# A linear-attention tile turned by a transfer: y token-major, moments from PSUM, other fillers

### What does this kernel compute?

```
def layer(x):                                   # x: (1, 16384, 1024) float32
    x = x + attn(layernorm(x))
    return x + ffn(layernorm(x))

def attn(x):                                    # 16 heads of 64
    q, k, v = heads(x @ Wq.T), heads(x @ Wk.T), heads(x @ Wv.T)
    a = sigmoid(heads(x @ Wg.T))
    h = a_t[..., None] * h + k_t[..., None] * v_t[..., None, :]   # for each token t
    y_t = einsum('bhd,bhde->bhe', q_t, h)
    return (layernorm(y) * gamma + beta) @ Wo.T

def ffn(x):                                     # hidden 3072, int32 weights / 127
    return (silu(x @ wg.T) * (x @ wu.T)) @ wd.T
```

### What does the change do?

y is now made token-major: in B the masked products and the queries are the weights, and bank `p_b[hp]` holds the heads of one parity for the 128 tokens. ScalarE copies it to `s_y`, VectorE takes its moments from the same banks, ScalarE forms the reciprocal root in the step B, and a transposing transfer brings y to `s_yT`, which C takes as weights. The sum matmuls and `p_m` are gone, the bank goes to the ring, and the fillers are placed anew.

```diff
-            counts = [(2, 1, 2, 1, 2)] * 4
+            counts = [(2, 2, 2, 1, 1)] * 4
         else:
             queue = [("F", hc, t4, k) for hc, t4 in early for k in "gu"]
-            counts = [(2, 1, 0, 1, 1), (2, 1, 0, 1, 1), (1, 1, 0, 1, 1), (1, 1, 0, 1, 1)]
+            counts = [(2, 4, 0, 0, 0)] * 4
...
-    s_y = [at(f"s_y{i}", D, BF16, 174 + 2 * i) for i in range(2)]
-    s_sq = at("s_sq", D, BF16, 178)
+    s_y = at("s_y", D, BF16, 174)
+    s_yT = at("s_yT", D, BF16, 176)
...
-    p_ring = [nc.alloc_psum_tensor(f"p_r{i}", [TILE, 512], F32) for i in range(3)]
+    p_ring = [nc.alloc_psum_tensor(f"p_r{i}", [TILE, 512], F32) for i in range(4)]
...
-    p_m = nc.alloc_psum_tensor("p_m", [TILE, 512], F32)
...  tensor_program, A
-                            t.wait_ge(a_sq, 2 * (r - 1) + par + 1)
-                            t.wait_ge(v_y, 2 * (r - 1) + par + 1)
+                            t.wait_ge(a_y, 2 * (r - 1) + par + 1)
+                            t.wait_ge(v_ys, 2 * (r - 1) + par + 1)
...  tensor_program, B
-                for par in range(2):
-                    t.wait_ge(v_mask, 2 * r + par + 1)
-                    t.wait_ge(v_h, 2 * w + par)
-                    s_hc = s_h[(2 * w + par) % 3]
-                    for h in range(16):
-                        hp, p = h % 2, h // 2
+                t.wait_ge(v_mask, 2 * (r + 1))
+                t.wait_ge(v_h, 2 * w + 1)
+                for p in range(8):
+                    for hp, par in ((0, 0), (1, 1), (0, 1), (1, 0)):
+                        h = 2 * p + hp
                         rows = slice(64 * hp, 64 * (hp + 1))
-                        out_ap = p_b[par][rows, C * p:C * (p + 1)]
+                        out_ap = p_b[hp][64 * par:64 * (par + 1), C * p:C * (p + 1)]
                         s_v = s_V[w % V_RING] if hp == par else s_VS[w % 2]
-                        t.matmul(out_ap, s_v[rows, 64 * h:64 * (h + 1)],
-                                 s_P[w % 2][rows, 512 * par + C * p:512 * par + C * (p + 1)],
-                                 start=True, stop=False)
+                        t.matmul(out_ap, s_P[w % 2][rows, 512 * par + C * p:512 * par + C * (p + 1)],
+                                 s_v[rows, 64 * h:64 * (h + 1)], start=True, stop=False)
                         at_c = 512 * p + TILE * wl + C * par
-                        mm = t.matmul(out_ap, s_hc[rows, 64 * p:64 * (p + 1)],
-                                      s_q[g % 2][rows, at_c:at_c + C], start=False, stop=True)
-                    mm.then_inc(pe_y, 1)
+                        mm = t.matmul(out_ap, s_q[g % 2][rows, at_c:at_c + C],
+                                      s_h[(2 * w + par) % 3][rows, 64 * p:64 * (p + 1)],
+                                      start=False, stop=True)
+                mm.then_inc(pe_y, 1)
...  tensor_program, C
-                t.wait_ge(v_y, 2 * (r + 1))
...
-                for j in range(8):
-                    t.matmul(p_m[:, c0:c0 + 1], s_y[w % 2][:, TILE * j:TILE * (j + 1)], c_one,
-                             start=(j == 0), stop=(j == 7))
-                t.wait_ge(a_sq, 2 * (r + 1))
-                for j in range(8):
-                    mm = t.matmul(p_m[:, c0 + 1:c0 + 2], s_sq[:, TILE * j:TILE * (j + 1)], c_one,
-                                  start=(j == 0), stop=(j == 7))
-                mm.then_inc(pe_ys, 1)
+                t.wait_ge(yt_in, 16 * (r + 1))
...
-                        mm = t.matmul(p_ring[b][:], s_y[w % 2][:, TILE * j:TILE * (j + 1)],
+                        mm = t.matmul(p_ring[b][:], s_yT[:, TILE * j:TILE * (j + 1)],
...  vector_program, B (the moments' two small operations in C are gone)
-                    v.wait_ge(pe_y, 2 * r + par + 1)
-                    v.tensor_copy(
-                        s_y[w % 2][:].rearrange("p (q c o) -> p q c o", q=8, o=C)[:, :, par, :],
-                        p_b[par][:].rearrange("p (q o) -> p q o", o=C)).then_inc(v_y, 1)
+                    v.wait_ge(a_y, 2 * r + hf + 1)
+                    v.bn_stats(sm[:, 6 * hf:6 * hf + 6], p_b[hf][:]).then_inc(v_ys, 1)
+                v.wait_ge(*own.last)
+                v.bn_aggr(sm[:, 12:14], sm[:, 0:12]).then_inc(v_yv, 1)
...  scalar_program, B (its part of C is gone)
                 if r:
-                    s.wait_ge(pe_ys, r)
-                for par in range(2):
-                    s.wait_ge(v_y, 2 * r + par + 1)
-                    s.activation(
-                        s_sq[:].rearrange("p (q c o) -> p q c o", q=8, o=C)[:, :, par, :],
-                        p_b[par][:].rearrange("p (q o) -> p q o", o=C), AF.Square).then_inc(a_sq, 1)
+                    s.wait_ge(yt_in, 16 * r)
+                s.wait_ge(pe_y, r + 1)
+                for hp in range(2):
+                    s.activation(s_y[:].rearrange("p (q e o) -> p q e o", q=8, o=C)[:, :, hp, :],
+                                 p_b[hp][:].rearrange("p (q o) -> p q o", o=C), AF.Copy).then_inc(a_y, 1)
+                s.wait_ge(v_yv, r + 1)
+                roots(s_st[2 + w % 2], a_ry)
...  sync_program, B
+                r = st[1] - 2
+                sy.wait_ge(a_y, 2 * (r + 1))
+                if r:
+                    sy.wait_ge(pe_o, 2 * r)
+                sy.dma_start(out=s_yT[:].rearrange("p (q c) -> p q c", c=TILE), in_=s_y[:],
+                             transpose=True).then_inc(yt_in, 16)
                 if st[1] + 2 < NW:
                     turn_k(st[1] + 2)
```

More of the change, by code:

```diff
@@ L270, in build_program @@
     xt_in = [S(f"xt_in{i}") for i in range(8)]
+    yt_in = S("yt_in")
     kt_in = [S(f"kt_in{i}") for i in range(2)]
@@ L283, in build_program @@
     pe_t, pe_kt = S("pe_t"), S("pe_kt")
-    pe_ys, pe_o, pe_f, pe_d = S("pe_ys"), S("pe_o"), S("pe_f"), S("pe_d")
-    a_e, a_S, a_E, a_v, a_sq, a_si = S("a_e"), S("a_S"), S("a_E"), S("a_v"), S("a_sq"), S("a_si")
+    pe_o, pe_f, pe_d = S("pe_o"), S("pe_f"), S("pe_d")
+    a_e, a_S, a_E, a_v, a_y, a_si = S("a_e"), S("a_S"), S("a_E"), S("a_v"), S("a_y"), S("a_si")
     a_r1 = S("a_r1")
@@ L290, in build_program @@
     v_m, v_s1, v_k, v_q, v_ec = S("v_m"), S("v_s1"), S("v_k"), S("v_q"), S("v_ec")
-    v_bw, v_wo, v_mask, v_add, v_h, v_y = S("v_bw"), S("v_wo"), S("v_mask"), S("v_add"), S("v_h"), S("v_y")
+    v_bw, v_wo, v_mask, v_add, v_h = S("v_bw"), S("v_wo"), S("v_mask"), S("v_add"), S("v_h")
     v_xn, v_t, v_km = S("v_xn"), S("v_t"), S("v_km")
+    v_yv = S("v_yv")
     v_ys, v_o, v_s2, v_hff, v_res = S("v_ys"), S("v_o"), S("v_s2"), S("v_hff"), S("v_res")
@@ L303, in build_program @@
     n_ring = 0
-    n_banks = 7
+    n_banks = 8
     for st in steps:
         if st == ("A", 0):
-            n_ring, n_banks = 0, 3
+            n_ring, n_banks = 0, 4
         for i in range(RING.get(st[0], 0)):
             if st[0] == "wo" and i >= 2:
-                bank[(*st, i)] = 1 + i
+                bank[(*st, i)] = 2 + i
             else:
@@ L355, in tensor_program @@
     def tensor_program(t):
-        busy = [None] * 7
+        busy = [None] * 8
         def ring(key):
@@ L463, in tensor_program @@
                         if r:
-                            t.wait_ge(a_sq, 2 * (r - 1) + par + 1)
-                            t.wait_ge(v_y, 2 * (r - 1) + par + 1)
+                            t.wait_ge(a_y, 2 * (r - 1) + par + 1)
+                            t.wait_ge(v_ys, 2 * (r - 1) + par + 1)
                         else:
-                            t.wait_ge(*busy[3 + par])
+                            t.wait_ge(*busy[4 + par])
                         for h in range(16):
@@ L484, in tensor_program @@
                         t.wait_ge(v_add, 2 * (w - 1) + par + 1)
-                    elif busy[5 + par] is not None:
-                        t.wait_ge(*busy[5 + par])
+                    elif busy[6 + par] is not None:
+                        t.wait_ge(*busy[6 + par])
                     rows = slice(C * par, C * (par + 1))
@@ L516, in tensor_program @@
                 r = w - 2
-                t.wait_ge(v_y, 2 * (r + 1))
-                if r >= 8:
-                    t.wait_ge(v_ys, r - 7)
-                c0 = 2 * (r % 8)
-                for j in range(8):
-                    t.matmul(p_m[:, c0:c0 + 1], s_y[w % 2][:, TILE * j:TILE * (j + 1)], c_one,
-                             start=(j == 0), stop=(j == 7))
-                t.wait_ge(a_sq, 2 * (r + 1))
-                for j in range(8):
-                    mm = t.matmul(p_m[:, c0 + 1:c0 + 2], s_sq[:, TILE * j:TILE * (j + 1)], c_one,
-                                  start=(j == 0), stop=(j == 7))
-                mm.then_inc(pe_ys, 1)
+                t.wait_ge(yt_in, 16 * (r + 1))
                 if r == 0:
@@ L690, in vector_program @@
                 r = w - 2
+                sm = s_st[2 + w % 2]
                 if r >= 2:
-                    v.wait_ge(pe_o, 2 * (r - 1))
-                for par in range(2):
-                    v.wait_ge(pe_y, 2 * r + par + 1)
-                    v.tensor_copy(
```

(19 more changed lines are left out.)

### Where does the old version spend its time?

How to read it: one execution, slowest core, us unless ns; L and a number is a source line. 1 busy time by engine, 2 the same in 40 slices (tenths; PEclk the granted TensorE clock), 3 DMA queues, 4 the chain that set the end, 5 groups by cost and what they waited for, 6 DMA issues and landing times.

```text
span 924.3 us, 16661 instructions; the slowest of 8 cores (915.5 to 924.3 us)
## 1 busy us (share of the span) xinstructions
PE 867.6 (94%) x6235; PEld 421.7 (46%) x6336; DVE 336.8 (36%) x587; ACT 263.6 (29%) x483; POOL 131.8 (14%) x138
## 2 busy tenths in 40 slices
PE   2799999999999999889999999999999999999998
PEld 0364445454544555444444444444444444444443
DVE  4526483764576357456411221221221211111111
ACT  1471158236723741356611111111111110000000
POOL 4200200221111111413031111011010000000000
PEclk9799999999999999999999999999999999999999
DMA  9997253544444275993289644664442002223222
GB/s 216 172 169 125 80 81 77 131 105 103 104 120 100 69 126 117 129 135 105 74 104 134 76 44 61 80 80 60 42 46 23 1 1 92 91 114 113 91 91 92
DMA packets 117534, 87.31 MB, mean 94 GB/s; under 512 B 96080, under 2 KB 98384, under 8 KB 117456
## 3 DMA queue, kind: packets, MB, share of 16 engines
q0 software_dynamic: 60288, 31.70, 27.0%
q1 hardware_dynamic: 57168, 54.54, 23.4%
HBM read 85.40 MB, written 19.40 MB: 113 GB/s over the span
## 4 chain that ended last, share of the span: by engine, by line
PE 84%; DMA 5%; issue 4%; DVE 3%; ACT 3%; POOL 1%; SPq 0%; DVEq 0%; ACTq 0%; POOLq 0%
PE p_r L550 33%; PE p_r L562 18%; PE p_r L434 11%; PE p_r L421 5%; PE p_r L399 5%; PE p_r L534 4%; DMA s_xr<-xs 2%; DMA s_wgu<-wui 2%; PE p_b L473 1%; PE p_s L490 1%; PE p_b L507 1%; PE p_s L399 1%; PE p_b L511 1%; PE p_r L410 1%; DVE s_st L574 1%
## 5 line engine op out<-in xcount | busy, mean ns | idle before, releaser
L550 PE MATMUL p_r<-s_x2T,s_wgu 128*128 128x512 bf16 x1497 | 330.6, 379 | 10.0 <-DMA s_wgu<-wui 4.0
L550 PEld LDWEIGHTS p_r<-s_x2T,s_wgu 128*128 128x128 bf16 x1536 | 149.4, 98 | 187.4 <-issue 8.8
L562 PE MATMUL p_r<-s_wd,s_hff 128*128 128x512 bf16 x752 | 165.1, 379 | 2.0 <-DVE s_hff L735 1.1
L735 DVE SCALAR_TENSOR_TENSOR s_hff<-p_r,s_act 128x512 bf16<-128x512 f32 x96 | 66.4, 691 | 250.1 <-PE p_r L550 234.7
L856 ACT ACTIVATE s_act<-p_r 128x512 f32<-128x512 f32 x96 | 57.2, 597 | 246.2 <-PE p_r L550 243.2
L562 PEld LDWEIGHTS p_r<-s_wd,s_hff 128*128 128x128 bf16 x768 | 75.1, 98 | 92.0 <-issue 1.6
L743 DVE TENSOR_TENSOR s_x<-p_r,s_x 128x512 f32<-128x512 f32 x32 | 22.1, 691 | 144.9 <-PE p_r L562 144.9
L1015 POOL TENSOR_TENSOR s_xr<-s_xr,s_bw 128x1024 f32<-128x1024 f32 x16 | 34.0, 2126 | 243.2 <-DMA s_xr<-xs 243.1
L399 PE MATMUL p_r<-s_wg,s_xT 128*128 128x512 bf16 x233 | 58.5, 403 | 9.3 <-DMA s_wg<-wgT 3.7
L421 PE MATMUL p_r<-s_wv,s_xT 128*128 128x512 bf16 x272 | 62.5, 385 | 1.4 <-issue 1.0
L434 PE MATMUL p_r<-s_xT,s_wk 128*128 128x512 bf16 (+1 forms) x272 | 58.4, 370 | 1.3 <-issue 1.3
(11 more groups left out here) (118 smaller groups left out, 730.1 us busy)
## 6 DMA issues: line engine op xcount, KB each, us to landing
s_xr<-xs SPq DMA_DIRECT2D x16, 512.0 KB, 5.4
x2d<-s_xr SPq DMA_DIRECT2D x16, 512.0 KB, 4.6
s_x<-x2d SPq DMA_DIRECT2D x16, 512.0 KB, 3.2
out<-s_x SPq DMA_DIRECT2D x15, 512.0 KB, 2.7
s_x<-xs SPq DMA_DIRECT2D x14, 512.0 KB, 6.1
s_wgu<-wgi POOLq DMA_DIRECT2D x24, 256.0 KB, 6.9
s_wgu<-wui POOLq DMA_DIRECT2D x24, 256.0 KB, 8.2
s_wd<-wdi POOLq DMA_DIRECT2D x8, 768.0 KB, 11.2
```

The source lines that it names most:

```text
L550: mm = t.matmul(p_ring[b][:], s_wgu[hc % 4][:, at_w + TILE * j:at_w + TILE * (j + 1)], s_x2T[:, 4096 * t4 + 512 * j:4096 * t4 + 512 * (j + ...
L562: mm = t.matmul(p_ring[b][:], s_hff[hc][:, TILE * ts:TILE * (ts + 1)], s_wd[:, D * hc + 512 * hf:D * hc + 512 * (hf + 1)], start=(hc == 0) ...
L735: v.scalar_tensor_tensor(s_hff[hc][:, 512 * t4:512 * (t4 + 1)], p_ring[bank[(*st, 0)]][:], SCL * SCL, s_act[i % 2][:], ALU.mult, ALU.mult) ...
```

### How long did it take before?

| what | value |
|---|---|
| time, median of 3 runs (lowest to highest) | 927.07 us (925.2 to 929.15) |
| profiled execution: its time, its span | 925.8 us, 924.3 us (cores 915.5 to 924.3) |
| TensorE busy | 867.6 us, 94% |
| VectorE, ScalarE, GpSimd busy | 336.8, 263.6, 131.8 us |
| chain that ended last: TensorE, DMA | 84%, 5% |
| granted clock, second of 40 slices (23 to 46 us) and from the third on | 0.7, then 0.9 or more |
| TensorE busy in 390 to 430 us (last group) | 34.66 of 40 us, DMA share 0.81 |

### Did it help?

New time over old: 1.0101, so slower.

The changed kernel took 935.6 us (933.8 to 939.9, four runs): the ratio to the kernel before is 1.0101, interval 1.0075 to 1.0128. Measured again on a second chip beside its own runs of the kernel before it took 931.7 us, ratio 1.0082 (1.0053 to 1.0112). So it is slower by about 1%, at the upper part of the forecast range. The ratios compare undisturbed runs alone, and leave out those in which the cores of one die ran at a lower clock.

A forecast was written before the change was run, and what follows sets the result against it. TensorE was taken to bound the attention stage. From 927 us, 11 us of gains came off, 3 us for a late y and 11 us for the exposed end were added: 930 us, range 921 to 938.

The forecast's parts named there:

- The forecast's sum: Whole kernel: 927 us before, 11 gained, 3 lost to late y, 11 lost at the attention stage's end, giving 930 us.
- the sum matmuls, the waits that go with them and the fourth bank: Attention stage, 16 tiles: matmuls 6.4 us, wait for squares 1.3, filler bank wait 1.6, other bank waits 2; about 11 gained.
- The tail: After the last projection: no hidden tiles left, TensorE idle about 9.5 us, some 1.5 us more at a lower clock.
- The rival forecast, a tail of 7 us: Turned y always in time and exposed tail only 7 us, as no Silu delays ScalarE: 920 us; chance of faster 0.22.
- replace work of like length beside the path: Each tile: moments on VectorE and the copy on ScalarE replace similar work off TensorE's path; no cost was added.
- The 3 us allowed for a late y: From the eighth tile on: weight and key transfers crowd the queues, so y's transfer is not fully covered; 3 us in all.
- The 18 us that the prediction gives for TensorE's waits for named producers: Attention stage, between 130 and 460 us: TensorE's waits for named producers add up to some 18 us.

### Why the forecast held in size, and which of its steps failed

**The outcome.** The kernel became slower by 0.8 to 1.0% (935.6 us on the first chip, where 930 was forecast). The main cause that one edit takes away is ScalarE's reciprocal root of y's variance in the step B: with the root alone moved back behind the fillers, into C, the kernel took 922.6 us, a ratio of 0.998. The second cause, about as large, is the use of all 24 early hidden tiles as fillers: the new filler counts alone, put into the kernel before, made it 1.1% slower. By medians over the cores, the 12 tiles ahead of the last group became 8.4 us faster, the last group 6.7 us slower than the same number of hidden tiles would have made it before (80.9 us against 74.2), and its end 11.3 us longer, the lowered clock included. The forecast's sum had the first and the third about right, and put the second at about nothing.

**The gain was there, in part by luck.** The prediction put 11 us on the sum matmuls, the waits that go with them and the fourth bank, over 16 tiles. From the first real tile to the start of the last group, 12 of the 16, the changed kernel was 8.4 us faster (246.9 us against 255.3), 0.7 us a tile, the figure of the sum; in two runs with the same code in these tiles it was 11 us, and with the root in C 13.3 us (242.0 us). The sum matmuls did take what was forecast, 0.41 us a tile. But a term as large was left out: with the operands of B's products exchanged and their order changed, B takes 0.69 to 0.82 us a tile in place of 1.13, or 4.9 us less in the 12 tiles. Half of B's products in these tiles, first before (129.5 to 384.5 us), then after (128 to 376 us; count, busy, mean ns, idle before):

```profile
L511 PE MATMUL p_b<-s_q,s_h 64*64 64x64 bf16 x384 | 13.9, 193 | 0.0
L510 PE MATMUL p_b<-s_h,s_q 64*64 64x64 bf16 x384 | 8.4, 193 | 0.0
```

There are as many matmuls, each as long, and more of them run at once; whether the operands or the order did it was not tried. That the total agreed all the same is luck: the late y of the eleventh tile (22.0 us at the median of the cores, 20.2 before) and the root took part of it back. In the last group nothing of the gain is left.

**The tail was right.** The prediction said that after the last projection TensorE would idle for about 9.5 us, since no hidden tile is left to cover the second layer norm and the last transposition, and lose 1.5 us at a lowered clock. Its own rows give 10.7 us (an issue at 455.43 us, 3.1 us to land, and a projection that ended at 447.86). The trace shows a wait of 10.1 us, and then 16 matmuls in 5.77 us, most of them at a granted clock of 0.50. With five extra products put into the pause they took 3.63 us, so the clock cost 2.1 us; the extra 8.8 us of products cost no time. The rival forecast, a tail of 7 us, didn't come: with ScalarE freed of one table load it was still 8.8 us.

**The step that failed** is the sentence that the moments and the copy "replace work of like length beside the path". It counted durations, not the order on ScalarE. In the step B, y's root stands between the Silus of the fillers. Each change between Silu and the logarithm loads a table, 1.28 us; there are 16 loads in the last group, 9 with the root in C. The kernel before had 17, but not ahead of the Silus that a projection needed. Between the table loads ScalarE also waits for VectorE's moments. The fillers' banks are emptied late, and in three tiles the projection waits 1.3 to 1.6 us for a bank, 4.3 us together, while y had landed 0.5 to 2.2 us before it began. With the root in C these waits vanish, the last group takes 76.3 us in place of 80.9, and the pause at the end falls from 10.1 to 8.8 us, by one table load. The 12 tiles ahead gain 2 to 5 us more, though no table is loaded there; 1.5 to 2.1 us of the upper figure are an earlier y in the eleventh tile; ScalarE waited 19.0 us in them for the moments of y, 3.1 us with the root in C. That this wait is how TensorE loses the time was not tried by itself.

The Trainium skill, in "ScalarE: Activation LUTs", section "What ACT_TABLE_LOAD costs", gives 1283 ns for a load and about 1380 ns of draining on top. The trace agrees with the first number, 1283 ns in every load; after the load at 449.68 us the next operation began at 450.97, so no second part is seen behind it. None stands ahead of it either: the load at 445.39 us began 0.02 us after ScalarE's operation before it, and Silu followed at 446.69, 1.3 us for the whole change of table.

**Terms that were left out.** The hidden weights were awaited for 8.6 us on the slowest core, 4.0 before, ahead of the first three hidden columns. Their first transfer was issued 5.4 us ahead of the last group at the median of the cores, 7.5 us ahead of it in the kernel before; the last group's fillers are not the reason, since with the new fillers alone TensorE's idle time ahead of hidden tiles stayed at 2.5 us at the median (2.6 before, 6.7 in the changed kernel). On seven of the eight cores sixteen matmuls behind such a pause ran at the lowered clock and took 5.1 to 6.3 us in place of 3.6. B waits 2.5 us for the state, since without fillers behind the projection VectorE is still at the residual and the moments of the tile before (to 441.5 us ahead of the last tile's B, which began at 444.41, when the state was done). The 3 us allowed for a late y were about right in size (3.2 us on the slowest core, 0.6 to 6.3 us over the cores of both measurements), but the crowding by weight and key transfers named for it was the lesser cause. In the eleventh tile y's transfer stood 3.5 to 5.8 us behind transpositions of normalised tiles in SyncE's order; the hidden weights only lengthened the transfer of the last group's first tile, to 6.8 to 14.4 us over the cores, and TensorE waited at most 1.9 us for it. The 18 us that the prediction gives for TensorE's waits for named producers are 14.5 us in the trace before, 19.1 us with those that name none; nothing above hangs on it.

**Where the tail's time would have gone.** It looks as if six fillers put back to the end would win 10 us. They didn't: moved there in the changed kernel, the pause went and the ratio was 1.0069 against 1.0082, since y was then awaited for 7.3 us and the state for 6.2 us. With the root in C the same move changed 0.998 to 0.997, within the intervals. With the root in C, three fillers between the products and the projection left 3.7 us of waiting for the transfer in the last group of the slowest core, and four left 1.6 us; the kernel before had one filler there.

### What carries over to other kernels?

Before a small operation is moved on an engine that is far from busy (ScalarE at 28% here), look at what stands behind it in that engine's order, and whether it changes the activation table: here one root in the wrong step cost about 8 to 11 us of 930. Price every product whose operands or order change, too: here that gave 0.4 us a tile which the sum didn't hold. Where fillers cover latencies, add up all latencies of a stage against all fillers; a step that lengthens one of them takes the cover from another, and here moving six fillers gave nothing back. Look also at the order in which one engine issues transfers: a short transfer that others wait for stood 5 us behind two that were needed only later. And a pause in front of TensorE costs the pause and then the lowered clock, here 10.1 and 2.1 us.

### What did the runs show of the hardware?

A transposing transfer of a 128x1024 tile from SBUF to SBUF landed 3.5 us after its issue at the median (3.1 to 10.3 us over 16, on the slowest core); those of the keys landed sooner than before, 3.2 us in place of 5.9 us, although they are issued behind y's. The 10.3 us is that of the last group's first tile, while hidden weights were being transferred; it has no experiment of its own.

The 64 matmuls of B, each 193 to 199 ns long on average, took 0.69 to 0.82 us together in the new order and 1.13 us in the old one.
